# Cross attention: which key tiles are transposed by DMA and which by TensorE, who evicts them, and how the next head's loads are cut

**Profile.** One profiled execution on the slowest core, in us unless ns is written; L12 is line 12 of the kernel. 1 busy time (PEld: TensorE's weight loads), 2 busy tenths in 40 slices (PEclk: granted clock), 3 DMA queues, 4 the chain that ended last, 5 costly groups with the idle time before them and its releaser, 6 DMA issues. The chain is left out here.

```text
span 3241.0 us, 72951 instructions
## 1 busy us (share of the span) xinstructions
PE 2573.9 (79%) x24489; PEld 1479.7 (46%) x24496; DVE 2671.3 (82%) x5732; ACT 2148.0 (66%) x2956; POOL 548.4 (17%) x1098
## 2 busy tenths in 40 slices
PE   5999997999995677777777777777777777776997
PEld 2333333444442445444444444444444454543675
DVE  5888887666665899989989999999999999977433
ACT  5777771133332788778878877887787787873532
POOL 0000000022222322212222222222221222110000
PEclk9999996999997899999989999999999899988899
DMA  5000001134446676676567567577666657552001
GB/s 173 2 2 1 2 2 46 37 105 112 112 112 144 117 125 115 109 123 116 107 122 125 100 116 126 97 122 122 113 111 122 120 99 126 100 124 79 1 0 46
DMA packets 874198, 294.42 MB, mean 91 GB/s; under 512 B 836602, under 2 KB 850666, under 8 KB 872452
## 3 DMA queue, kind: packets, MB, share of 16 engines
q1 hardware_dynamic: 873988, 291.94, 45.6%
HBM read 75.03 MB, written 39.90 MB: 35 GB/s over the span
## 5 line engine op out<-in xcount | busy, mean ns | idle before, releaser
L1248 DVE TENSOR_SCALAR_CACHE_REDUCE p_sc<-p_ps_s,p_nsq 128x1000 f32<-128x1000 f32 x1344 | 1605.4, 1254 | 127.8 <-PE p_ps_s L1124 127.6
L1224 ACT ACTIVATE p_e<-p_sc,p_low 128x3072 uint16<-128x3072 f32 x448 | 1249.6, 2789 | 325.9 <-POOL p_low L1089 262.9
L1124 PE MATMUL p_ps_s<-p_kT,p_qs 96*128 96x500 bf16 x2688 | 852.4, 401 | 417.6 <-DVE p_sc L1248 332.9
L1149 PEld LDWEIGHTS p_ps_o<-p_vh,p_et 128*128 128x128 f16 (+1 forms) x10528 | 471.4, 98 | 403.3 <-issue 124.9
L1149 PE MATMUL p_ps_o<-p_vh,p_et 128*128 128x32 f16 (+1 forms) x10528 | 476.6, 178 | 64.1 <-DMA p_et<-p_e 64.1
L1124 PEld LDWEIGHTS p_ps_s<-p_kT,p_qs 96*128 (+1 forms) x2688 | 161.6, 99 | 579.5 <-DVE p_sc L1248 446.2
L1136 PE MATMUL p_ps_t<-identb,p_e 128*128 128x128 bf16 x5152 | 418.7, 226 | 3.9 <-ACT p_e L1224 1.7
L1136 PEld LDWEIGHTS p_ps_t<-identb,p_e 128*128 128x128 bf16 x5152 | 313.7, 101 | 5.9 <-issue 3.2
L1208 ACT ACTIVATE p_et<-p_ps_t 128x512 int32<-128x512 int32 x448 | 249.7, 557 | 70.7 <-PE p_ps_t L1136 70.7
L489 PE MATMUL p_ps_u<-p_pair,p_w 128*64 128x448 f32 x896 | 215.7, 581 | 21.7 <-DVE p_pair L320 18.2
L320 DVE TENSOR_SCALAR p_pair<-p_hn,p_hb 128x112 f32<-128x112 f32 x1120 | 218.1, 271 | 5.2 <-issue 2.9
(11 more groups left out here) (179 smaller groups left out, 2797.7 us busy)
## 6 DMA issues: line engine op xcount, KB each, us to landing
k_parts_T<-p_kTs SPq DMA_DIRECT2D x96, 187.5 KB, 5.9
p_kT<-k_parts_T SPq DMA_DIRECT2D x48, 375.0 KB, 5.4
p_ctxT<-in_ctxT SPq DMA_DIRECT2D x24, 500.0 KB, 4.1
v_rows<-p_vf SPq DMA_DIRECT2D x48, 250.0 KB
p_vf<-v_rows SPq DMA_DIRECT2D x16, 736.0 KB, 10.4
p_qs<-q_ints_T SPq DMA_DIRECT2D x48, 112.0 KB, 6.3
p_xa<-in_x SPq DMA_DIRECT2D x4, 896.0 KB, 10.7
p_y<-in_x SPq DMA_DIRECT2D x1, 3584.0 KB, 13.1
```

The lines of the kernel that those rows point to most:

```text
L1124: ins = pe.matmul(ps_s[:, g % 2, b, 0:MW], qs[:, hp, ds(t * P, P)], kT[:, hp, g * GW + b * MW:g * GW + (b + 1) * MW], start=True, stop=True)
L1149: ins = pe.matmul(ps_o[:, hp, ds(t * HD, HD)], et[0:rows, par, j, :].bitcast(FP16), vh[0:rows, hp, j * HD:(j + 1) * HD], start=(j == 0), s ...
L1224: act.activation(e[:, par, lo:hi], sc[:, par, lo:hi], ACT.Exp, bias=low[:, par, 0:1], scale=-1.0, accum_out=sums[:, hp, t * NEXP + part:t ...
L1248: dve.tensor_scalar(sc[:, par, g * GW:(g + 1) * GW].rearrange("p (b n) -> p b n", b=GB), ps_s[:, g % 2, :, 0:MW], nsq[:, ds(n, 1)], None, ...
```

**Starting point.**

| what | value |
|---|---|
| median of 3 runs | 3243.13 us (3241.73 to 3254.66) |
| profiled execution | 3242.87 us, span 3241.0 us |
| first and last product of the stage start | 1032.5 and 2891.1 us |
| busy over the span | PE 79%, DVE 82%, ACT 66%, POOL 17% |
| in the stretch 1200 to 2890 us (1690 us) | PE 1277.29, DVE 1597.56, ACT 1356.70, POOL 390.11 us busy, DMA share 0.64 |
| VectorE idle before a score copy, waiting for products, 1199 to 2893 us | 92.2 us in 58 waits |

**Task.**

```python
q = _fq_sym(q * scale, axis=-1)
k = _fq_sym(k, axis=-1)
v = _fq_sym(v, axis=2)
attn = jnp.einsum('bhqd,bhkd->bhqk', q, k)
attn = jax.nn.softmax(attn.astype(jnp.float32), axis=-1)
attn = _fq_unsigned(attn, axis=-1)        # s = max / 255, round(attn / s) * s
out = jnp.einsum('bhqk,bhkd->bhqd', attn, v)
```

**Change tried.**

- The two parts of the exponential are tiles 0 to 22 and 23 to 46. The first part's 23 tiles are now turned by TensorE (groups of 8, 8 and 7, in slots 0, 1 and 4 of the next step), the second part's 24 tiles by the DMA transpose, issued when the second exponential is done.
- All three evictions are on ScalarE: two after the first exponential, one after the second. VectorE has none.
- VectorE's score copy no longer scales by the query's scale: ScalarE's exponential takes it as its scale. GpSimd takes the maximum of the raw products and makes the bias in two more operations.
- The loads of the next head are cut into 13 pieces (4 of values with the short one of the last tile, 6 of keys, 3 of queries); piece t is issued in step t, behind that step's transfer. In the last head the loads for the stage behind are issued so, also in 13 pieces; before, they went out at the start of the stage.

```diff
@@ -927,14 +927,16 @@
         GW = KEYS // SG
         GB = GW // 500
         MW = GW // GB
-        CUTS = (0, 24, 47)
+        CUTS = (0, 23, 47)
         NEXP = len(CUTS) - 1
-        NB = 6
+        EDGES = (0, 8, 16, 23, 31, 39, 47)
+        NB = len(EDGES) - 1
         TB = 8
         PAD = TILES * P
-        FLOWN = (0,)
-        TURNED = ((3, "act"), (4, "dve"), (5, "act"))
-        NT = len(TURNED)
+        FLOWN = (1,)
+        TURN_AT = ((0, 1), (1, 1), (4, 1))
+        EVAC_AT = ((0, 1), (0, 1), (1, 1))
+        NT = len(TURN_AT)
         LN255 = float(np.log(255.0))
         VB = 5
         VFIRST = 4
...
-        low = sb("low", [P, 2, SG])
+        high = sb("high", [P, 2, SG // 2])
+        shift, bias = sb("shift", [P, 2]), sb("bias", [P, 2])
...
+        VCUTS = (0, 12, 24, 36, TILES)
+        ND = 9
+        PIECES = len(VCUTS) - 1 + ND
...
-            def load(h, hp):
-
-                later(sp, s["qk"], SG * RT * (h - 1))
-                sp.sem_inc(s["held_sp"], 1)
-                for part in range(3):
-                    sp.dma_start(kT[part * HD:(part + 1) * HD, hp, :], kT_dram[part, ds(h * HD, HD), :])\
-                      .then_inc(s_kq[hp], 16)
-                    sp.dma_start(qs[part * HD:(part + 1) * HD, hp, :], qT_dram[ds(h * HD, HD), :])\
-                      .then_inc(s_kq[hp], 16)
-                later(sp, s["vr"], VPARTS * h)
-                sp.sem_inc(s["held_sp"], 1)
-                sp.dma_start(vf[:, 0:(TILES - 1) * HD].rearrange("p (j d) -> p j d", d=HD),
...
+            def values_in(h, lo, hi):
+
+                if lo == 0:
+                    later(sp, s["vr"], VPARTS * h)
+                    sp.sem_inc(s["held_sp"], 1)
+                full = min(hi, TILES - 1)
+                sp.dma_start(vf[:, lo * HD:full * HD].rearrange("p (j d) -> p j d", d=HD),
+                             v_dram[lo * P:full * P, :].rearrange("(j p) d -> p j d", p=P)[:, :, ds(h * HD, HD)])\
+                  .then_inc(s["vf"], 16)
+                if hi == TILES:
+                    sp.dma_start(vf[0:REST, full * HD:hi * HD], v_dram[full * P:KEYS, ds(h * HD, HD)]).then_inc(s["vf"], 16)
+
+            def keys_in(h, hp, part, half):
+
+                if part == 0 and half == 0:
+                    later(sp, s["qk"], SG * RT * (h - 1))
+                    sp.sem_inc(s["held_sp"], 1)
+                at = slice(half * KEYS // 2, (half + 1) * KEYS // 2)
+                sp.dma_start(kT[part * HD:(part + 1) * HD, hp, at], kT_dram[part, ds(h * HD, HD), at]).then_inc(s_kq[hp], 16)
+
+            def queries_in(h, hp, part):
+
+                sp.dma_start(qs[part * HD:(part + 1) * HD, hp, :], qT_dram[ds(h * HD, HD), :]).then_inc(s_kq[hp], 16)
+
+            def load(h, hp, piece):
+
+                if piece < len(VCUTS) - 1:
+                    values_in(h, VCUTS[piece], VCUTS[piece + 1])
+                elif piece < len(VCUTS) + 5:
+                    keys_in(h, hp, (piece - len(VCUTS) + 1) // 2, (piece - len(VCUTS) + 1) % 2)
+                else:
+                    queries_in(h, hp, piece - len(VCUTS) - 5)
+
             def step(n, t, hp, k, n2):
-                if t == 1 and not last_head(hp, k):
-                    load(2 * k + hp + 1, 1 - hp)
                 for part in FLOWN:
                     fly(n, part, t % 2, n2)
+                if t < PIECES and not last_head(hp, k):
+                    load(2 * k + hp + 1, 1 - hp, t)
+                if t < len(ahead[1]) and last_head(hp, k):
+                    out, src = ahead[1][t]
+                    sp.dma_start(out, src).then_inc(ahead[2], 16)
 
             sp.wait_ge(s["pad"], 2)
-            load(0, 0)
-            fetch(sp, ahead)
+            for piece in range(PIECES):
+                load(0, 0, (piece + len(VCUTS) - 1) % PIECES)
...
-            LINKS = (SG - 2) // 2 + (SG - 2) % 2
-
-            def lowest(n, par):
+            LINKS = SG // 2 + 1
+
+            def highest(n, par):
...
+                for i in range(SG // 2):
+                    last = 2 * i + 2 >= SG
+                    pool.wait_ge(s["copy"], SG * n + (SG if last else 2 * i + 3))
+                    if i > 0:
+                        pool.wait_ge(s["top"], LINKS * n + i)
+                    pool.sem_inc(s["held_pool"], 1)
+                    at = 2 * i + 1
+                    src = top[:, par, 0:1] if i == 0 else high[:, par, i - 1:i]
+                    if last:
+                        pool.tensor_scalar(high[:, par, i:i + 1], src, top[:, par, at:at + 1], None, ALU.max)\
+                            .then_inc(s["top"], 1)
                     else:
-                        pool.tensor_scalar(low[:, par, at:at + 1], src, top[:, par, at:at + 1], None, ALU.min)\
-                            .then_inc(s["top"], 1)
-                    src = low[:, par, at:at + 1]
-                    done += 0 if end else 1
-                    at += 2 if two else 1
-                assert done == LINKS, (done, LINKS)
+                        pool.tensor_scalar(high[:, par, i:i + 1], src, top[:, par, at:at + 1], top[:, par, at + 1:at + 2],
+                                           ALU.max, ALU.max).then_inc(s["top"], 1)
+                pool.wait_ge(s["top"], LINKS * n + SG // 2)
+                pool.tensor_tensor(shift[:, par:par + 1], high[:, par, SG // 2 - 1:SG // 2], nsq[:, ds(n, 1)], ALU.mult)\
+                    .then_inc(s["top"], 1)
+                pool.wait_ge(s["top"], LINKS * n + LINKS)
+                pool.sem_inc(s["held_pool"], 1)
+                pool.tensor_scalar(bias[:, par:par + 1], shift[:, par:par + 1], LN255, None, ALU.add)\
+                    .then_inc(s["bias"], 1)
...
-                    for i in range(g * NT // SG, (g + 1) * NT // SG):
-                        if not never(n, 1):
-                            turn(n - 1, TURNED[i][0], 1 - par)
+                    for i, (slot, lag) in enumerate(TURN_AT):
+                        if slot == g and not never(n, lag):
+                            turn(n - lag, i, (par + lag) % 2)
...
-                    act.activation(e[:, par, lo:hi], sc[:, par, lo:hi], ACT.Exp, bias=low[:, par, 0:1], scale=-1.0,
+                    act.activation(e[:, par, lo:hi], sc[:, par, lo:hi], ACT.Exp, bias=bias[:, par:par + 1],
+                                   scale=sq[:].rearrange("p h t -> p (h t)")[:, ds(n, 1)],
                                    accum_out=sums[:, hp, t * NEXP + part:t * NEXP + part + 1]).then_inc(s["exp"], 1)
-                    if not never(n, 1):
-                        for i in mine[part * len(mine) // NEXP:(part + 1) * len(mine) // NEXP]:
-                            evac(n - 1, i, 1 - par)
+                    for i, (after, lag) in enumerate(EVAC_AT):
+                        if after == part and not never(n, lag):
+                            evac(n - lag, i, (par + lag) % 2)
...
-                                  ps_s[:, g % 2, :, 0:MW], nsq[:, ds(n, 1)], None, ALU.mult, ALU.min,
+                                  ps_s[:, g % 2, :, 0:MW], 1.0, None, ALU.mult, ALU.max,
                                   accum_out=top[:, par, g:g + 1]).then_inc(s["copy"], 1)
...
-                    if not never(n, 1):
-                        for i in mine[g * len(mine) // SG:(g + 1) * len(mine) // SG]:
-                            evac(n - 1, i, 1 - par)
...
-        (wp[:], a["Wp"].rearrange("(c p) n -> p c n", p=P)), (bp[:], row_of(a["bp"], P)),
-        (raw0[:].rearrange("p (c n) -> p c n", c=DC), weight_sources(a)[0]),
+        (bp[:], row_of(a["bp"], P)),
+        *((wp[:, c, :], a["Wp"].rearrange("(c p) n -> p c n", p=P)[:, c, :]) for c in range(DC)),
+        *((raw0[:, c * FFN + lo:c * FFN + lo + FFN // 2], weight_sources(a)[0][:, c, lo:lo + FFN // 2])
+          for c in range(DC) for lo in (0, FFN // 2)),
```

More of the change, by code:

```diff
@@ L959, in cross_attention @@
         ps_o = pb("ps_o", [P, 2, 512])
-        s = {n: sem("s_" + n) for n in "nsq pad qk copy top bias exp T evd eva pv chain norm vf vn vr held_sp held_pool".split()}
+        s = {n: sem("s_" + n) for n in "nsq pad qk copy top bias exp T eva pv chain norm vf vn vr held_sp held_pool held_act".split()}
         s_kq = [sem("s_kq0"), sem("s_kq1")]
         s_fly = [[sem(f"s_fly{par}{part}") for part in range(NEXP)] for par in range(2)]
-        ND = 6
+        VCUTS = (0, 12, 24, 36, TILES)
+        ND = 9
+        PIECES = len(VCUTS) - 1 + ND
         def group(i):
-            return range(i * TB, min((i + 1) * TB, TILES))
+            return range(EDGES[i], EDGES[i + 1])
         def groups(part):
-            return [i for i in range(NB) if CUTS[part] <= i * TB < CUTS[part + 1]]
-        def turned(i):
-            return [j for j, _ in TURNED].index(i)
+            return [i for i in range(NB) if CUTS[part] <= EDGES[i] < CUTS[part + 1]]
         def part_of(i):
             return next(p for p in range(NEXP) if i in groups(p))
[L981 to L985, removed]
         def bank(par, i):
```

(55 more changed lines are left out.)

**Forecast.** The prediction took VectorE to bound the stage, at 8.3 us a step with eviction and waits. Its terms, -140 - 50 - 10 + 20 + 135 + 30, summed to -15 us, so 3228 us, range 3150 to 3295.

**Outcome.** The edit cost 1.3% of the run time.

The changed kernel takes 3285.34 us (median of 4, 3284.01 to 3290.42) where the kernel before, on the same chip, takes 3242.43 us: a ratio of 1.0127, 95% interval 1.0100 to 1.0154. It is slower by 43 us. The time lies within the forecast range, but the forecast itself, 3228 us, was a little faster than before, and the kernel is slower. The kernels of the experiments ran on two other chips, where the kernel before took 3244.74 us (first four) and 3247.61 us (last two); a difference between kernels of different chips carries these 2 to 5 us.

A forecast was written before the change was run, and what follows sets the result against it.

The forecast's parts named there:

- Evictions off VectorE: On VectorE: the eviction, 153.8 us busy, leaves; some 140 us count because it overlaps its neighbours.
- less waiting behind the loads: On VectorE: perhaps 50 of the 127.8 us waiting for products go, since loads no longer come in one block.
- the start of the stage: At the stage's start: the loads for the stage behind no longer go out there, 10 us less.
- ScalarE's fuller pace: ScalarE reaches about 7.1 us a step and the exponential starts 1.7 us behind the last copy: 20 us allowed.
- The end of the collision of the loads with a transfer: Loads no longer come in one block in front of transfers: perhaps 50 us of VectorE's waiting for products goes.
- The stall at the border of the heads: At 15 head borders: the last query piece lands late, VectorE idles some 9 us each, 135 us lost.
- a lower clock: On TensorE after the idling at head borders: it restarts at its lower level, 2 us each, 30 us.
- the sum of -15: Whole kernel: -140 - 50 - 10 + 20 + 135 + 30 = -15 us, so 3228 us, about the same.
- The strongest way to the other side: ScalarE, full, cannot keep pace with its waits; the step settles at 7.8 instead of 7.54 us: 58 us more, 3286 us.

**Why the prediction was right and wrong.**

**The main cause.** The kernel became 43 us slower (3285.3 against 3242.4) because two pieces of each head's loads, issued one a step behind each step's DMA transpose, land too late. The transpose now follows the second exponential and takes SyncE 3.6 us to issue. The last query piece, of step 12, makes TensorE wait 8.6 us in front of the next head's first product: with it issued two steps sooner, and the two query pieces ahead of it one step, the kernel took 3142.0 instead of 3285.3 us. The last value piece, of step 3, makes GpSimd wait 7.2 us in front of its bias operation: with it issued two steps sooner, the two value pieces ahead of it one step, and the queries left late, the kernel took 3214.0 us. With both sooner it took 3072.2 us, so they cost 143 and 71 us, together 213, and the rest of the change is worth 170 us (173 against the kernel before on the same chip). With the loads in a row as before and all else changed it took 3140.9 us.

**The gains came out right as a sum, and that was in part luck.** Evictions off VectorE (140), less waiting behind the loads (50) and the start of the stage (10), less ScalarE's fuller pace (20), were put at 180 us; without the two late pieces the kernel is 170 us faster than before. The terms missed in opposite directions.

- The eviction less ScalarE's pace was put at 120 us and gave 87. A regular block (one step, 128 query rows) went from 7.68 to 7.29 us, 0.39 in place of 0.5 us over 224 steps: VectorE was busy only 6.8 us of it, but ScalarE was busy 7.30 of 7.32 us. Right beneath lies a loop of 7.25 us from the last score copy over bias, first exponential, first eviction and transposes back to the last copy: with ScalarE's third eviction cut to a seventh its work fell to 6.93 us, the block to 7.26, and the kernel only from 3072.2 to 3057.2 us. The forecast named ScalarE's fullness, but did not trace the loop; that the loop sets the block is read from its waits, and no run shortened it.
- The end of the collision of the loads with a transfer was put at 50 us and gave about 62: with the two pieces in time, its block went from 12.35 to 7.53 us in fourteen heads, 4.4 us each beyond what a regular block gained. Some 23 us more came in other blocks, mostly in the first of a head and in two around VectorE's normalisation of the head before.
- The start was put at 10 us and lost 5 of its first wait (26.7 to 21.5 us for the first head's second block; 26.1 where the loads for the stage behind stayed at the start). The end of the stage takes part of it back, which the forecast left out: the last step's transfer now comes behind its second exponential, TensorE waits 3.3 us for it, and from the last score copy to the last product with values it is 17.5 us in every kernel with the new order and 13.1 us in both with the old one.

**The stall at the border of the heads was named and sized rightly.** The forecast counted bias, exponentials, evictions, the issue of the transfer and the landing of the queries, and came to 15 us from the last score copy to the landing and 9 us of idling at each of 15 borders, 135 us, with 30 us for a lower clock. The trace has 14.8 us from that copy to the landing, and VectorE stood 8.54 us (8.6 us of block length, 130 us in all). The clock's part was about half: the five blocks behind the stall ran at granted clocks of 0.78 to 0.93, but with the queries in time they and the rest of the head gave back only 1.2 us a head, 17 us. In six of the heads another stall of TensorE stays, about 3 us where the program's loop over pairs of heads turns; it stood 5 us there in the kernel before. All told the late queries cost 143 us instead of 165.

**The step that failed is a term that the sum put at nothing: the values.** The count of issue, landing and first user, made for the last query piece, applies to the last value piece too. It lands 3.4 us behind its issue in step 3, behind the second exponential and the transfer, and GpSimd wants the values at the start of its step 4, in front of the bias. The forecast took the pieces to be a help everywhere but at the queries. Measured, this wait cost 71 us: the block that it lengthened fell from 12.08 to 7.66 us with the values sooner. These 71 us turn the sum of -15 (180 gained, 165 lost) into the measured +43 (170 gained, 213 lost to both late pieces); with them the forecast's own terms would have made +56.

**The strongest way to the other side was the wrong one.** It had ScalarE settle at 7.8 us a step and came to 3286 us, the measured time by accident: the regular step is 7.29 us, and with its loads in time the kernel takes 3072 us.

**The place matters, not the pieces.** In the kernel before, whose transfer follows the first exponential, the same pieces stall the border by 3 us instead of 8.6 and GpSimd's wait for the values lengthens no block; the kernel became 19 us faster than with its loads in one go (3228.8 against 3247.6 us). So neither the pieces nor the new order of the transposes is slower alone: the new order with its loads in a row took 3140.9 us. The late transfer with pieces behind it is slower.

**What to carry to other kernels.**

When loads are cut up and hung behind a periodic transfer, count for each last piece when it is issued, when it lands and when its first user asks, on every engine that uses it: here one piece was 8.6 us late at TensorE and another 7.2 us at GpSimd, and moving each by two steps (the pieces between by one) gave 213 us. An engine that serves two purposes in order passes a wait on: GpSimd's wait for values came out as a late bias, an idle ScalarE, a held PSUM buffer and a 4.3 us gap on VectorE. When the busiest engine is relieved, add up the next one's work and follow the loop through the buffers, since both stood within 0.1 us of each other here (7.30 and 7.25 us). And look at single rounds before taking a mean: here the mean of the first block hid a stall in six of the fourteen heads.

**What was not expected of the hardware.**

- VectorE's score copy with a constant as its factor and a maximum took 1195 ns (start to start 1.12 us) where the one with the query's scale from SBUF and a minimum took 1254 ns (1.18 us); which of the two differences does it was not tried. Over 1344 copies it is 72 us of VectorE's busy time (1605.4 less 1533.3), about half as much as the eviction.
- The exponential with the scale from SBUF beside the bias took 2884 ns on average instead of 2789, 95 ns more for the same 6000 columns in two parts. The Trainium skill, "ScalarE: Activation LUTs", in the section "What ACT_TABLE_LOAD costs", states that each such operand adds about 93 ns to an instruction; by these rows the trace agrees. Over 448 exponentials it is 42 us moved to the engine that became the fullest.
- The granted clock: behind a stall of TensorE of 8.6 us it was 0.86 in the next block and 0.78, 0.80, 0.85 and 0.93 in those behind, between its two levels (1.00 is 2.4 GHz, 0.50 is 1.2 GHz), and back at 1.00 only in the sixth, though TensorE was busy 6.5 to 7.1 us of each. The windows of the first two and the sixth (bounds, us, busy us of PE, PEld, DVE, ACT, POOL, clock, DMA share, GB/s):

```profile
1752.52:1760.03 7.51, 6.84 (x96) 4.76 (x93) 6.82 (x11) 4.54 (x5) 0.73 (x2) 0.86 0.01 2
1760.03:1768.43 8.40, 6.54 (x81) 4.17 (x79) 6.81 (x15) 6.40 (x5) 1.42 (x5) 0.78 0.50 95
...
1791.59:1798.96 7.37, 5.66 (x84) 3.87 (x82) 6.94 (x14) 7.36 (x8) 0.69 (x3) 1.00 0.72 129
```

  A product of 1000 keys took 1.01 us right behind the stall and 0.60 us before it. With the queries early the third block of a head was down to 7.35 us from 7.71.
